# Recurrent attention with a sign-weight gate on eight cores: where the scaled activations are formed, and the order of loads and small steps around them

## The edit

The multiply for x2 moves from GpSimd to VectorE, as one instruction that also applies the layernorm weight, at three places in a block; ScalarE adds the bias and does so between its other steps. The four large subtractions on x2 (t_sum) are spread over blocks 6 and 7. SyncE issues the gate's weight slices ahead of the denominators' way through DRAM, and what follows a block's pairs one block later; the first pair comes later in its block. GpSimd issues the next group's four weight parts at blocks 1, 2, 3 and 5 of a group in place of all at its start. kv_j follows p2 where it followed p5. Some VectorE steps (inverse, kv_out, two evictions of transposes, s_first) change places.

```diff
...
-        PAIRS = {2: (0,), 3: (1,), 4: (2, 3), 5: (4,), 6: (5, 6), 7: (7,)}
+        PAIRS = {2: (None, 0), 3: (1, None), 4: (2, 3), 5: (4, None), 6: (5, 6), 7: (7, None)}
...
-            return [8 * (g - 1) + p for p in PAIRS.get(b, ())] if g else []
+            if not g:
+                return None, None
+            return tuple(None if p is None else 8 * (g - 1) + p for p in PAIRS.get(b, (None, None)))
...
...
-        def x2_chunks(b):
-
-            return range(3 * b - 3, KC if b == 5 else 3 * b)
+        def x2_chunks(g, b):
+
+            return range(3 * b - 3, KC if b == 5 else 3 * b) if g == 3 and 1 <= b < 6 else ()
...
...
                 for a in pairs_in(g, b):
-                    if a % 8 + 3 < 8:
+                    if a is not None and a % 8 + 3 < 8:
                         load_rb(a + 3)
-                    if a % 2 and a // 2 < 12:
+                    if a is not None and a % 2 and a // 2 < 12:
                         swap_head(a // 2)
...
...
                 if g and b == 0:
+                    if g >= 2:
+                        after_pairs(g - 1, 7)
                     if g < 3:
...
...
                     load_max(early + 2)
-                if g and b == 1:
+                if g and b == 2:
                     den_back(g - 1)
-                after_pairs(g, b)
+                if g:
+                    after_pairs(g, b - 1)
                 if late is not None and late + 2 < 2 * KC:
...
...
                                 ).then_inc(sem["wsx_in"], 16)
+            after_pairs(NG - 1, 7)
             E.wait_ge(sem["p7"], NKV)
...
             for b in range(1, NB):
-                if b == 1:
-                    den_out(NG - 1)
-                    den_back(NG - 1)
                 if b + 1 < NB:
...
                     load_ws(0, b + 1)
-                after_pairs(NG, b)
+                if b == 1:
+                    den_out(NG - 1)
+                if b == 2:
+                    den_back(NG - 1)
+                after_pairs(NG, b - 1)
                 if b <= 6:
...
...
             for g in (1, 2):
-                for j, name, cnt in ((0, "t3", g), (1, "p5", NPB * g), (3, "p3", NPB * g), (2, "t4", g)):
-                    E.wait_ge(sem["p1" if j == 0 else "p2"], NPB * g)
-                    E.wait_ge(sem[name], cnt)
-                    if j == 1:
-                        E.wait_ge(sem["t2"], g)
-                    load_w(g + 1, j)
-            for n in range(NPB * (NG - 1), NKV):
-                g, b = divmod(n, NPB)
-                if b:
-                    E.wait_ge(sem["p1"], n + 1)
-
-                if 1 <= b < 6:
-                    for kc in x2_chunks(b):
-                        if kc == 0:
-                            E.wait_ge(sem["r12_ev"], 2)
-                        else:
-                            E.wait_ge(sem["x2"], kc)
-                        E.tensor_tensor(out=x2tmp[:, :], in0=XT[:, kc * SEQ:kc * SEQ + TOWN], in1=R12B[:, :],
-                                        op=ALU.mult).then_inc(sem["x2a"], 1)
+                E.wait_ge(sem["t3"], g)
+                E.wait_ge(sem["p1"], NPB * g + 2)
+                load_w(g + 1, 0)
+                E.wait_ge(sem["p1"], NPB * g + 3)
+                E.wait_ge(sem["p5"], NPB * g)
+                E.wait_ge(sem["t2"], g)
+                load_w(g + 1, 1)
+                E.wait_ge(sem["p1"], NPB * g + 4)
+                E.wait_ge(sem["p3"], NPB * g)
+                load_w(g + 1, 3)
+                E.wait_ge(sem["p1"], NPB * g + 6)
+                E.wait_ge(sem["t4"], g)
+                E.wait_ge(sem["p2"], NPB * g)
+                load_w(g + 1, 2)
             for do in range(KC):
...
...
                 k_relu(KSj, Kt, 2 * (n % NPB) + 1, "krj")
+
+            def x2_out(kc):
+                E.wait_ge(sem["x2a"], kc + 1)
+                E.activation(out=x2T[:, kc * TOWN:(kc + 1) * TOWN], in_=x2tmp[:, :], func=AF.Identity,
+                             bias=cst[:, C_LNB + kc:C_LNB + kc + 1]).then_inc(sem["x2"], 1)
...
...
                     den_copy(g - 1)
+                if n:
+                    relu_j(n - 1)
                 if late:
                     normalise(8 + 2 * n)
-                if n:
-                    relu_j(n - 1)
                 if n == NKV - 1:
...
                     sign1(0)
+                kcs = x2_chunks(g, b)
+                if kcs:
+                    x2_out(kcs[0])
                 E.wait_ge(sem["p5"], n + 1)
...
                     normalise(9 + 2 * n)
+                if kcs:
+                    x2_out(kcs[1])
                 E.wait_ge(sem["p6"], n + 1)
...
...
                 k_relu(KSi, E1, 2 * b, "kri")
+                for kc in kcs[2:]:
+                    x2_out(kc)
                 if late:
...
                     trans_out(9 + 2 * n)
-                if g == 3 and 1 <= b < 6:
-                    for kc in x2_chunks(b):
-                        E.wait_ge(sem["x2a"], kc + 1)
-                        E.activation(out=x2T[:, kc * TOWN:(kc + 1) * TOWN], in_=x2tmp[:, :], func=AF.Identity,
-                                     scale=cst[:, C_LNW + kc:C_LNW + kc + 1],
-                                     bias=cst[:, C_LNB + kc:C_LNB + kc + 1]).then_inc(sem["x2"], 1)
             E.wait_ge(sem["mc"], 5)
...
...
                                 ).then_inc(sem["ke1"], 1)
+
+            def x2_mul(kc):
+
+                if kc:
+                    E.wait_ge(sem["x2"], kc)
+                else:
+                    E.wait_ge(sem["r12_ev"], 2)
+                E.scalar_tensor_tensor(out=x2tmp[:, :], in0=XT[:, kc * SEQ:kc * SEQ + TOWN],
+                                       scalar=cst[:, C_LNW + kc:C_LNW + kc + 1], in1=R12B[:, :], op0=ALU.mult,
+                                       op1=ALU.mult).then_inc(sem["x2a"], 1)
...
...
                 early_max, late_max = maxes(g, b)
+                early_pair, late_pair = pairs_in(g, b)
+                kcs = x2_chunks(g, b)
                 if n:
                     c22(n - 1)
+                if 1 <= n < 5:
+                    trans_out(7 + 2 * n)
                 if late:
...
...
                     t_three(g)
-                for a in pairs_in(g, b)[:1]:
-                    pair(a)
+                if early_pair is not None:
+                    pair(early_pair)
+                if kcs:
+                    x2_mul(kcs[0])
+                if g == 3 and b >= 6:
+                    t_sum(2 * b - 11)
                 if late and n < 3:
...
                     s_one(n + 1)
-                if g and b == 0:
-                    kv_out(g - 1)
-                if g and b == 1:
-                    inverse(g - 1)
+                if kcs:
+                    x2_mul(kcs[1])
...
                 add(E1[:, :], BY, E1[:, :], "c11")
+                if g and b == 0:
+                    kv_out(g - 1)
                 if g == 3 and b == 0:
...
...
                     t_four(g)
+                for kc in kcs[2:]:
+                    x2_mul(kc)
+                if g == 3 and b >= 6:
+                    t_sum(2 * b - 10)
+                if n == NKV - 1:
+                    s_first(0)
...
...
                 add(v_view(Vxi), h_view(BZ), h_view(E2[:, :]), "c12")
+                if g and b == 1:
+                    inverse(g - 1)
                 if g == 3 and b == 0:
...
                     E.reduce_max(out=s11r[0:1, 128:129], in_=s11r[0:1, 0:128], axis=AX.X).then_inc(sem["mc"], 1)
-                for a in pairs_in(g, b)[1:]:
-                    pair(a)
-                if late:
-                    trans_out(9 + 2 * n)
+                if late_pair is not None:
+                    pair(late_pair)
                 if n == 23:
...
...
                                     scalar2=None, op0=ALU.mult).then_inc(sem["mc"], 1)
-                if g == 3 and b == 6:
-                    t_sum(1)
-                    t_sum(2)
-                if g == 3 and b == 7:
-                    t_sum(3)
-                    t_sum(4)
-            s_first(0)
             c22(NKV - 1)
...
             for b in range(NB):
-                if b == 1:
+                early_pair, late_pair = pairs_in(NG, b)
+                if b == 2:
                     inverse(NG - 1)
-                for a in pairs_in(NG, b)[:1]:
-                    pair(a)
+                if early_pair is not None:
+                    pair(early_pair)
                 E.wait_ge(sem["f2"], b + 1)
...
...
                 add(E5[:, :], pm[b % 2][:, :], E5[:, :], "d22")
-                for a in pairs_in(NG, b)[1:]:
-                    pair(a)
+                if late_pair is not None:
+                    pair(late_pair)
             for n in range(NU):
...
...
                     kv_p4(n - 1)
-                for a in pairs_in(g, b)[:1]:
-                    pair(a)
+                early_pair, late_pair = pairs_in(g, b)
+                if early_pair is not None:
+                    pair(early_pair)
...
...
```

(16 more changed lines are left out.)

## What the kernel has to compute

```python
xn = layernorm(x)                                  # eps 1e-5, x is 4 x 2048 x 2048
Q = relu(xn @ Wq.T + bq) * decay                   # 16 heads of 128
K = relu(xn @ Wk.T + bk) * decay;  V = xn @ Wv.T + bv
KV = K.T @ V per head;  Ksum = K.sum over positions
s = (Q @ KV) / (Q . Ksum + 1e-6) @ Wo.T + bo
x2 = layernorm(xn) * ln_weight + ln_bias           # eps 1e-5
g = silu((x2 @ sign(Ws).T) * max|Ws| * gamma + beta)
out = x + s * g
```

## The kernel as it stood

| what | value |
|---|---|
| median of 3 runs (lowest to highest) | 879.19 us (877.21 to 888.14) |
| the profiled execution's time; its span on the slowest core | 877.74 us; 876.2 us |
| busy: TensorE, VectorE, ScalarE, GpSimd | 782.1, 444.4, 248.1, 73.0 us |
| of 300 to 380 us: TensorE, VectorE busy; granted clock | 79.15, 59.84 us; 1.00 |
| of 540 to 580 us: TensorE, VectorE busy; granted clock | 35.66, 18.61 us; 0.91 |
| of 580 to 620 us | 30.25, 18.20 us; 0.83 |
| of 640 to 660 us | 8.07, 1.09 us; 0.82 |
| of 660 to 680 us | 12.58, 4.66 us; 0.67 |
| of 720 to 740 us | 14.29, 5.00 us; 0.83 |

### Its profile

One profiled execution on the slowest core, in us unless ns is written; L12 is line 12 of the kernel. 1 busy time (PEld: TensorE's weight loads), 2 busy tenths in 40 slices (PEclk: granted clock), 3 DMA queues, 4 the chain that ended last, 5 costly groups with the idle time before them and its releaser, 6 DMA issues.

```text
span 876.2 us, 12031 instructions; the slowest of 8 cores (865.5 to 876.2 us)
## 1 busy us (share of the span) xinstructions
PE 782.1 (89%) x3859; PEld 360.8 (41%) x3859; DVE 444.4 (51%) x663; ACT 248.1 (28%) x312; POOL 73.0 (8%) x90
## 2 busy tenths in 40 slices
PE   1799999899999999989999989878855998999997
PEld 1444444454444444434444434333322433444443
DVE  4620016975477576866768754544512433244433
ACT  3652213553122121112112134331334646300000
POOL 0021000001010000100000034430000000400000
PEclk9999999999999999999999999987996998999999
DMA  8999965604969644796352011103237736999851
GB/s 241 251 153 182 182 150 137 204 34 85 156 118 181 162 120 121 143 181 181 104 140 97 14 50 37 44 18 132 108 61 242 227 127 211 159 230 244 232 164 76
DMA packets 41546, 124.84 MB, mean 142 GB/s; under 512 B 5360, under 2 KB 10608, under 8 KB 37520
## 3 DMA queue, kind: packets, MB, share of 16 engines
q1 hardware_dynamic: 28944, 90.53, 33.6%
q0 software_dynamic: 12544, 33.56, 24.7%
HBM read 142.81 MB, written 14.81 MB: 180 GB/s over the span
## 4 chain that ended last, share of the span: by engine, by line
PE 72%; DMA 9%; DVE 7%; issue 6%; ACT 3%; POOL 1%; DVEq 0%; SPq 0%; ACTq 0%; POOLq 0%
PE pm L1151 42%; PE pm L1100 13%; PE pm L1343 13%; DMA WS<-ws 2%; PE kvp L1130 2%; DMA od<-QR 2%; DMA dn<-m_RB 1%; ACT m_KSj L547 1%; POOL x2tmp L492 1%; PE pt L1087 1%; DMA xf<-x 1%; DVE XT L791 1%; DVE m_bst L729 1%; DVE m_Kt L788 1%; PE pt L1123 1%
## 5 line engine op out<-in xcount | busy, mean ns | idle before, releaser
L1151 PE MATMUL pm<-WR,XT 128*128 128x512 bf16 x512 | 126.4, 392 | 0.0
L1151 PE MATMUL pm<-WT,SX 128*128 128x512 bf16 x512 | 122.6, 383 | 0.0
L1151 PE MATMUL pm<-WR,SX 128*128 128x512 bf16 x512 | 121.8, 381 | 0.1
L1100 PE MATMUL pm<-XT,WQ 128*128 128x512 bf16 x512 | 112.7, 382 | 2.3 <-DVE XT L743 2.3
L788 DVE TENSOR_TENSOR m_E<-pm,m_E 128x512 f32<-128x512 f32 x56 | 38.5, 688 | 89.4 <-PE pm L1151 89.2
L1100 PEld LDWEIGHTS pm<-XT,WQ 128*128 128x128 bf16 x512 | 50.2, 98 | 63.0 <-issue 4.6
L1151 PEld LDWEIGHTS pm<-WT,SX 128*128 128x128 bf16 x512 | 50.6, 99 | 61.9 <-issue 4.4
L1151 PEld LDWEIGHTS pm<-WR,SX 128*128 128x128 bf16 x512 | 50.2, 98 | 61.6 <-issue 2.3
L1151 PEld LDWEIGHTS pm<-WR,XT 128*128 128x128 bf16 x512 | 48.7, 100 | 55.8 <-issue 6.3
L1151 PE MATMUL pm<-x2T,XT 128*128 128x512 bf16 x192 | 48.9, 411 | 25.1 <-ACT m_E L708 25.1
L1151 PE MATMUL pm<-WT,XT 128*128 128x512 bf16 x256 | 63.3, 392 | 7.9 <-DVE m_Vxj L788 7.9
(11 more groups left out here) (124 smaller groups left out, 873.5 us busy)
## 6 DMA issues: line engine op xcount, KB each, us to landing
xf<-x SPq DMA_DIRECT2D x16, 1024.0 KB, 9.5
WM<-ws SPq DMA_DIRECT2D x32, 512.0 KB, 4.8
WS<-ws SPq DMA_DIRECT2D x15, 1024.0 KB, 7.8
WQ<-wq POOLq DMA_DIRECT2D x16, 512.0 KB, 19.3
WR<-wk POOLq DMA_DIRECT2D x16, 512.0 KB, 24.1
WR<-wv POOLq DMA_DIRECT2D x16, 512.0 KB, 18.2
m_RB<-rc SPq DMA_DIRECT2D x32, 256.0 KB, 4.4
xres<-xT SPq DMA_DIRECT2D x16, 512.0 KB, 10.0
```

The lines of the kernel that those rows point to most:

```text
L1100: m = E.matmul(out=pm[u % 4][:, :], lhsT=WQ[dq][:, kc * 128:(kc + 1) * 128], rhs=XT[:, kc * SEQ + tt * 512:kc * SEQ + (tt + 1) * 512], sta ...
L1151: m = E.matmul(out=bank, lhsT=lhs(k), rhs=rhs(k), start=(first and k == 0), stop=(last and k == 7), skip_group_check=True)
```

## Measured

The edit saved 6.5% of the run time.

The changed kernel takes 822.59 us (median; 821.88 to 826.29) against 879.56 us beside it, a ratio of 0.935 with a 95% interval of 0.929 to 0.942. It is faster by 57 us; the forecast was 835 us in 822 to 854 us.

The account below looks back on a forecast made before the run. TensorE was taken to bound the kernel, with the change acting where it does not run full. From 879 us, 18 (last K/V group), 25 (gate) and 1 (weights by parts) came off: 835 us, range 822 to 854 us.

Parts of the forecast that it names:

- The term that was too small: Last K/V group: x2 multiply on VectorE, spread subtractions and later kv_j gain 18 of 26 us lost to waits and half clock.
- the chunks' rounds between VectorE and ScalarE: Last K/V group: x2 chunks fit on VectorE, but each passes VectorE and ScalarE in turn, so only 18 of 26 us gained.
- a block at full clock at 13.5 us: Last K/V group: 56 matmuls need 12.1 us, with K'V and pairs 13.5 us, against 17.8 us a block before.
- The rival: Last K/V group: 16 x2 chunks each delay TensorE by a full round, 39 us together, 874 us remains; within 2%: 0.06.
- The gate: Gate: two waits for ScalarE's copy, 25.1 us, plus about 5 us slow clock; 5 us left for denominators; gain 25 us.
- The weights a part per block: K/V groups: issuing the next group's weights by parts was counted as 1 us gained.

## Looking back

### Why the prediction was right, and which term was too small

**Main cause.** The 57 us (879.56 to 822.59 us) are two stretches in which TensorE waited for other engines and then ran at a lower clock. The last K/V group fell from 135.8 to 107.1 us (medians of eight cores) and the gate from 119.9 to 94.6 us; TensorE's granted clock rose from 0.90 and 0.89 to 1.00 in both. With single parts put back, the old x2 scheme together with the earlier kv_j cost 21.9 us in the group, the large subtractions in pairs 8.7 us, and the denominators' trip ahead of the gate's weight slices 17.8 us in the gate. Elsewhere the slowest cores gained 0.9 us ahead of the first denominators and lost 3.9 us in the two groups ahead of the last.

**The last group: two delays, both taken away.** The first was the K half that kv_j needs, which came late. In the chain before, ScalarE reached it behind its x2 steps and, through them, behind GpSimd's multiply (9.6 of 14.2 us of waits), or VectorE reached its part of it behind a sum that ran 2.63 us beside that multiply (4.4 us). With the old x2 scheme put back alone the group took 115.0 us, with kv_j one product earlier alone 109.1 us, with both 129.0 us. So 21.9 us hang on these two parts jointly, while the sum of them taken singly is 9.9 us: a later kv_j leaves room for a late K half, and a punctual K half needs no room. How the 21.9 us split between GpSimd's multiply and ScalarE's order was not measured. The second delay was VectorE, which ran two large subtractions of 2.3 us in a row ahead of m_Vxj, the V half, for which TensorE waited, twice. With the pairs put back the group took 115.8 us, 8.7 us more. The two add up to 30.6 us, against 28.7 us measured between before and after; they were not put back together.

**The term that was too small: the forecast took 18 us, of 26 us lost, for this group; on the slowest core it was 31.9 us.** The forecast had ScalarE late behind the x2 rounds, which the runs bear out, but not VectorE's long sums beside GpSimd. The 13.9 us that it missed are three items.

- It gave away 8 us for the chunks' rounds between VectorE and ScalarE. A chunk cost 1284 ns on VectorE, near the 1209 ns taken from a reduction of the same size, and VectorE waited 8.5 us for ScalarE in all. But VectorE is busy 81.6 of the group's 107.1 us, and TensorE waited for everyone together 2.3 us between 498 and 642 us.
- It put a block at full clock at 13.5 us. After the change six blocks take 78.8 us, 13.1 us each, so the six gained 28.0 us where 26 us were thought lost: 2.0 us.
- It counted six blocks, from the kv_j of the first to that of the seventh, and nothing outside them. From there to the last denominators the kernel before took 24.5 us (612.92 to 637.44), the one after 19.3 us (589.17 to 608.50); ahead of the six it took 7.7 us and now takes 9.0 us. Together 3.9 us; kv_j's own move by one product, about 1.7 us, only shifts time from the end to the start.

**Some luck in the total.** The measured 822.59 us lies 0.6 us above the low end of the range of 822 to 854 us. The last group gained 13.9 us more than forecast and the gate 2.0 us more; the two groups ahead of the last lost 3.9 us where 1 us of gain was counted. Without that unforeseen loss the time would have come out below the range.

**The rival did not come about.** The strongest way to no gain was that each of the 16 chunks holds TensorE up by its round through VectorE and ScalarE, 39 us in all. Only in the block with four chunks does the chain of waits pass through them, and that block takes 14.0 us from kv_j to kv_j (562.23 to 576.19), 1.0 us more than the one before it.

**What GpSimd cost by itself.** With the multiply alone back on GpSimd and ScalarE's new order kept, the group took 113.0 us, 5.9 us more. In that kernel five sums on VectorE, one in each block, took 2.37 to 2.66 us where all 24 after the change take 0.68 or 0.69 us (one of 2.38 us began at 534.41 us, beside a GpSimd multiply from 534.11 us). That the long sums make up the 5.9 us is argued; they were not tried apart from the multiply's own 2.1 us. The Trainium skill, page "SBUF — State Buffer", section "Who interferes with whom", says that a VectorE instruction with two SBUF inputs contends with a GpSimd instruction that reads SBUF; the trace agrees, with 2.38 us beside 0.69 us.

**The gate: 25 us forecast, 27.0 us on the slowest core, 25.3 us by the medians.** Here term and mechanism held. SyncE issued the next weight slice only when the denominators had gone out to DRAM and come back, and ScalarE stood at that slice's sign ahead of a copy that TensorE needed. With the denominators put ahead again the gate took 112.4 us in place of 94.6 us, 17.8 us more, with one wait of 17.1 us. The rest, 25.3 - 17.8 = 7.5 us, fits the other wait of before (5.7 us, behind a block's pairs) and the lower clock after it (32 matmuls in 9.20 us, against 6.92 us in the next stretch); that part was not put back by itself.

**The weights a part per block: 1 us forecast, 3.9 us lost on the slowest cores in the groups in which they act.** The median over cores lost less, 222.0 to 224.1 us for the two groups. A gain of another part is there, since kv_j's later place took away waits for m_KSj (with it undone, TensorE waits 9.6 us for them, all but 2.2 us ahead of the last group, and the two groups take 230.8 us). It is more than paid back by a new wait that the forecast did not see. The chain after the change, 290 to 310 us:

```profile
293.10 1.22 DVE m_maxg L792
294.38 0.33 SPq L321
294.80 6.96 DMA rc<-m_dc
301.82 5.81 DMA m_RB<-rc
308.33 0.69 DVE m_Vxj L796
309.16 3.57 PE pm L1177 x8
```

SyncE sends the denominators back only after a load that waits for one of VectorE's maxima; VectorE then stands at the first pair for the broadcast, and TensorE behind it. TensorE waits for m_Vxj in this way twice, 10.5 us in all between 300 and 500 us, and the eight matmuls behind the wait take 3.57 us. In the kernel before, the same return was issued at 290.17 us, ahead of that load, with the DMA engines 8% busy, and took 2.4 us; after, it goes out at 294.80 us, beside that load and a weight part issued at 291.01 us, with the DMA engines 89% busy, and takes 6.96 us. Whether an earlier return would give the wait back was not tried, nor was the change of the weights' loads alone.

### What to carry to other kernels

When an engine waits behind several others in order, two repairs may cover the same delay: undo them singly and together before sizing either. Where engines and a DMA queue work in program order, ask of each item what it waits for and who stands behind it; a long round trip belongs behind the loads that the next block needs. Compare variants by stretches between events that all of them have: the median of the gate stayed between 94.1 and 95.1 us in the five kernels that leave it as it is after the change, while the total moved by several microseconds through stretches that no edit touched.

### What the runs showed of the hardware

- These waits cost more than their length. In the last group TensorE's idle time fell by 20.0 us, but the group by 31.9 us; the other 11.9 us were matmuls at a lower clock. After waits of 4.25 us (before), 5.81 us (after) and 17.1 us (denominators ahead of the slices) the next eight matmuls took 3.57, 3.57 and 3.54 us, against 6.92 us for 32 in a later stretch of the gate without a wait. The granted clock in the three short stretches is 0.50 to 0.52, the level of 1.2 GHz; in the long one it is 1.00, 2.4 GHz.
- A 128x1024 multiply took 2142 ns (median) on GpSimd in the kernel before, bf16 in and f32 out, and 1284 ns on VectorE with a second multiply in it: 1.67 to 1. The Trainium skill, page "Trainium Architecture — The Big Picture", section "The five engines, in one table", puts streaming elementwise work on GpSimd at twice VectorE's time; this trace has less.
- The return of the denominators, `rc<-m_dc`, 16 KB, took 1.45 us when the gate's slices waited behind it, 2.4 us in a K/V group before with the DMA engines 8% busy, and 6.96 us after with them 89% busy.
- The two groups ahead of the last vary with the core and the run although their code is the same: in five kernels that differ only behind the third denominators, these began between 491.0 and 509.8 us.
